# A mixture-of-experts layer's slot loop written out, and its indirect transfers without carriers

### What does this kernel compute?

```python
x = x + 0.5 * ffn(layernorm(x))        # 8 experts of 128 -> 512 -> 128, the best 2 for each token
x = x + attention(layernorm(x))
x = x + 0.5 * ffn(layernorm(x))

# ffn: w_full holds each token's two softmax weights, renormalised, 0 elsewhere
hid = silu(h @ Wg) * (h @ Wi)
acc = acc + hid @ Wo * we[:, None]      # summed over the experts
```

### What does the change do?

The loops over slots are written out turn by turn for all four engines, with constants in all waits; there are 39 slots and not 40; carriers, copies and the ring `row_now` are gone, the two indirect transfers take their offsets straight from `idx` and wait themselves; the wait for an earlier round's transfers goes with the ring; and POOL waits, ahead of the first mixture's fetches, until its own eight low parts are complete. The tables made in the routing have 39 columns. Attention is not touched.

```diff
-SLOTS = -(-(2 * TILES + E - 1) // 4) * 4
+SLOTS = 2 * TILES + E - 1
...
-            def copy_index(it, c):
-
-                j, r = slot_no(it, c), c % RING
-                pool.tensor_copy(out=row_now[:, r, :], in_=idx[:, ds(j, 1), :].rearrange("p a k -> p (a k)")).then_inc(q.row_now, 1)
-
-            def fetch(it, c):
-
-                j, r = slot_no(it, c), c % RING
-
-                wait(pool, q.stored[(c + 1) % 2], (slot_half_no(it, c + 1) - 3) * 16)
+            def fetch(j):
+
+                r = j % RING
 
                 wait(pool, q.xgT, j - RING + 1)
-                pool.wait_ge(q.row_now, j + 1)
-
-                pool.tensor_tensor(out=carrier[:, r:r + 1], in0=halves[:, 0, 0:1], in1=halves[:, 0, 0:1], op=ALU.add)
-                copy_index(it, c + 1)
                 pool.indirect_dma_start(xg[:, r, :], None, x_tok,
-                                        bass.IndirectOffsetOnAxis(ap=row_now[:, r, 0:1], axis=0)).then_inc(q.xg[r], 16)
-
-            def send(it, c):
-
-                j, r = slot_no(it, c), c % RING
+                                        bass.IndirectOffsetOnAxis(ap=idx[:, j, 0:1], axis=0)).then_inc(q.xg[r], 16)
+
+            def send(j):
 
                 pool.wait_ge(q.y, j + 1)
-                pool.tensor_tensor(out=carrier[:, RING + r:RING + r + 1], in0=halves[:, 0, 0:1], in1=halves[:, 0, 0:1],
-                                   op=ALU.add)
-                pool.indirect_dma_start(y_tok, bass.IndirectOffsetOnAxis(ap=row_now[:, r, 1:2], axis=0),
-                                        y_out[:, c % 2, :], None).then_inc(q.stored[c % 2], 16)
+                pool.indirect_dma_start(y_tok, bass.IndirectOffsetOnAxis(ap=idx[:, j, 1:2], axis=0),
+                                        y_out[:, j % 2, :], None).then_inc(q.stored[j % 2], 16)
...
-            if f == 1:
+            if f == 0:
+                pool.wait_ge(w_lo_done, E)
+            else:
                 pool.wait_ge(a_pv, 2 * TILES)
             ahead = RING - 3
-            copy_index(None, 0)
-            for c in range(ahead):
-                fetch(None, c)
-            for c in range(3):
-                fetch(None, c + ahead)
-                send(None, c)
-            with pool.Fori(0, SLOTS // RING - 1) as it:
-                for c in range(3, RING + 3):
-                    fetch(it, c + ahead)
-                    send(it, c)
-            for c in range(SLOTS - ahead, SLOTS):
-                send(None, c)
+            for j in range(ahead):
+                fetch(j)
+            for j in range(SLOTS):
+                if j + ahead < SLOTS:
+                    fetch(j + ahead)
+                send(j)
...
-            for c in range(-1, 4):
-                turn(None, c)
-            with eng.Fori(0, SLOTS // RING - 1) as it:
-                for c in range(4, 4 + RING):
-                    turn(it, c)
-            for c in range(SLOTS - 4, SLOTS + 2):
-                turn(None, c)
+            for c in range(-1, SLOTS + 2):
+                turn(c)
```

More of the change, by code:

```diff
@@ L39, in quarter_no, with uses @@
     return c // 4 if it is None else it + c // 4
[L42 to L52, removed]
+def uses(r, ring):
+    return len(range(r, SLOTS, ring))
 def wait(eng, sem, value):
@@ L119, in macaron_kernel @@
         halves = sb("halves", [P, 4, TILES])
-        carrier = sb("carrier", [P, 2 * RING])
         st6 = sb("st6", [P, TILES + 1, 6])
@@ L142, in macaron_kernel @@
         idx_f = sb("idx_f", [P, 2, SLOTS])
-        idx = sb("idx", [P, SLOTS + 1, 2], u32)
+        idx = sb("idx", [P, SLOTS, 2], u32)
         yg = sb("yg", [P, 2, 2, D])
@@ L241, in __init__ @@
                 self.xg = xg_sems
-                self.xg_base = 16 * (SLOTS // RING) * f
+                self.xg_base = [16 * uses(r, RING) * f for r in range(RING)]
                 self.stored = [sem(f"stored{r}_{f}") for r in range(2)]
                 self.gathered = [sem(f"gathered{r}_{f}") for r in range(2 + 2 * f)]
-                self.row_now, self.rows, self.hot, self.inv, self.idx = (
-                    sem(f"row_now_{f}"), sem(f"rows_{f}"), sem(f"hot_{f}"), sem(f"inv_{f}"), sem(f"idx_{f}"))
+                self.rows, self.hot, self.inv, self.idx = (
+                    sem(f"rows_{f}"), sem(f"hot_{f}"), sem(f"inv_{f}"), sem(f"idx_{f}"))
         ffn = [Phase(0), Phase(1)]
@@ L313, in sync_program @@
             for r in range(2):
-                sp.wait_ge(q.stored[r], 16 * SLOTS // 2)
+                sp.wait_ge(q.stored[r], 16 * uses(r, 2))
             for i in range(4):
@@ L684, in slots_act, with turn, slot_turns @@
             q = ffn[f]
[L686 to L689, removed]
+            def turn(j):
+                ok = lambda n: 0 <= n < SLOTS
+                if ok(j + 1):
                     act.wait_ge(q.xgT, j + 2)
                     wait(act, q.up, j)
-                    act.activation(xg_h[:, (c + 1) % 2, :], xg_p, ACT.Copy).then_inc(q.xgh, 1)
-                if ok(c):
+                    act.activation(xg_h[:, (j + 1) % 2, :], xg_p, ACT.Copy).then_inc(q.xgh, 1)
+                if ok(j):
                     act.wait_ge(q.gate, j + 1)
                     wait(act, q.h, j - 1)
-                    act.activation(s_act[:, c % 2, :], gate_p[c % 2], ACT.Silu).then_inc(q.silu, 1)
-                if ok(c - 2):
+                    act.activation(s_act[:, j % 2, :], gate_p[j % 2], ACT.Silu).then_inc(q.silu, 1)
+                if ok(j - 2):
                     act.wait_ge(q.outp, j - 1)
[L700 to L704, removed]
-            for c in range(-1, 4):
-                turn(None, c)
-            with eng.Fori(0, SLOTS // RING - 1) as it:
-                for c in range(4, 4 + RING):
-                    turn(it, c)
-            for c in range(SLOTS - 4, SLOTS + 2):
-                turn(None, c)
+                    wait(act, q.stored[j % 2], (j - 2) // 2 * 16)
+                    act.activation(y_out[:, j % 2, :], y_p, ACT.Copy).then_inc(q.y, 1)
+            slot_turns(turn)
+        def slot_turns(turn):
+            for c in range(-1, SLOTS + 2):
+                turn(c)
         def attention_act(act):
@@ L923, in route_dve @@
             dve.tensor_copy(low_row[:, :], MISC[:, SLOTS:2 * SLOTS])
-            dve.scalar_tensor_tensor(out=copy_no, in0=MISC[:, 0:SLOTS], scalar=0.0, in1=pad_no[:, :],
+            dve.scalar_tensor_tensor(out=copy_no, in0=MISC[:, 0:SLOTS], scalar=0.0, in1=pad_no[:, :, :].rearrange("p a r -> p (a r)")[:, 0:SLOTS],
                                      op0=ALU.is_equal, op1=ALU.mult)
@@ L952, in slots_dve, with turn @@
             q = ffn[f]
[L954 to L957, removed]
+            def turn(j):
+                ok = lambda n: 0 <= n < SLOTS
+                if ok(j + 1):
                     dve.wait_ge(q.xgh, j + 2)
-                    dve.tensor_tensor(xg_l[:, (c + 1) % 2, :], xg_p, xg_h[:, (c + 1) % 2, :].bitcast(f32),
+                    dve.tensor_tensor(xg_l[:, (j + 1) % 2, :], xg_p, xg_h[:, (j + 1) % 2, :].bitcast(f32),
                                       ALU.subtract).then_inc(q.xgl, 1)
-                if ok(c):
+                if ok(j):
                     dve.wait_ge(q.silu, j + 1)
@@ L964, in turn @@
                     wait(dve, q.hT, j - 1)
-                    dve.tensor_tensor(h_act[:, c % 2, :], up_p[c % 2], s_act[:, c % 2, :], ALU.mult).then_inc(q.h, 1)
-                if ok(c - 1):
+                    dve.tensor_tensor(h_act[:, j % 2, :], up_p[j % 2], s_act[:, j % 2, :], ALU.mult).then_inc(q.h, 1)
+                if ok(j - 1):
                     dve.wait_ge(q.hT, j)
                     wait(dve, q.outp, j - 2)
-                    dve.tensor_copy(hT_sb[:, (c - 1) % 2, :], hT_p[(c - 1) % 2]).then_inc(q.hTs, 1)
-            slot_turns(dve, turn)
+                    dve.tensor_copy(hT_sb[:, (j - 1) % 2, :], hT_p[(j - 1) % 2]).then_inc(q.hTs, 1)
+            slot_turns(turn)
         def attention_dve(dve, st):
@@ L1134, in slots_pe, with turn @@
             w_col = {}
[L1136 to L1141, removed]
+            def turn(j):
+                ok = lambda n: 0 <= n < SLOTS
+                if j % 4 == 0:
+                    lo, hi = max(j - 4, 0), min(j + 4, SLOTS)
                     _, vals_ = nc.values_load_multi_w_load_instructions(
-                        slot_w[0:1, ds(slot_no(it, lo), hi - lo)], engines=[mybir.EngineType.PE], min_val=0, max_val=WE * (E - 1),
+                        slot_w[0:1, lo:hi], engines=[mybir.EngineType.PE], min_val=0, max_val=WE * (E - 1),
                         skip_runtime_bounds_check_because="slot_w is min(., E - 1) * WE")
                     w_col.update(zip(range(lo, hi), vals_))
-                w_up, w_down = w_col.get(c), w_col.get(c - 2)
-                if ok(c):
+                w_up, w_down = w_col.get(j), w_col.get(j - 2)
+                if ok(j):
                     wait(pe, q.xgl, j + 1)
[L1149 to L1154, removed]
+                if ok(j + 1):
```

(17 more changed lines are left out.)

8 lines of the change are left out of this document (3 added, 5 removed).

### What does the profiler show before the change?

How to read it: one execution, slowest core, us unless ns; L and a number is a source line. 1 busy time by engine, 2 the same in 40 slices (tenths; PEclk the granted TensorE clock), 3 DMA queues, 4 the chain that set the end, 5 groups by cost and what they waited for, 6 DMA issues and landing times.

```text
span 625.6 us, 12482 instructions
## 1 busy us (share of the span) xinstructions
PE 518.0 (83%) x3412; PEld 357.7 (57%) x3413; DVE 394.0 (63%) x858; ACT 322.0 (51%) x618; POOL 304.6 (49%) x657
## 2 busy tenths in 40 slices
PE   6139999999349999999999999998731999999960
PEld 6028889898224544444445454442421788888850
DVE  4835555555238888888888888881048455555536
ACT  3723333333111488888888888879721433333310
POOL 6895888887511112222222222111422688888840
PEclk9999999999755699999999999999955899999995
DMA  7771111111143434444454444411220111111116
GB/s 237 238 207 31 47 44 47 43 46 42 44 99 78 90 83 109 105 110 120 114 139 109 108 111 99 103 30 27 56 62 5 35 44 47 46 42 46 46 39 192
DMA packets 108070, 51.95 MB, mean 83 GB/s; under 512 B 73152, under 2 KB 95040, under 8 KB 108032
## 3 DMA queue, kind: packets, MB, share of 16 engines
q1 hardware_dynamic: 101856, 40.48, 25.3%
q0 software_dynamic: 5120, 10.50, 5.3%
q10 hardware_dynamic: 1056, 0.52, 0.3%
HBM read 30.89 MB, written 20.58 MB: 82 GB/s over the span
## 4 chain that ended last, share of the span: by engine, by line
PE 58%; DVE 13%; POOL 8%; issue 7%; DMA 7%; ACT 4%; SPq 1%; POOLq 0%; DVEq 0%; ACTq 0%
PE S L1193 10%; PE MISC L1173 9%; PE PVB L1221 9%; DVE mx L1026 7%; PE ST L1164 5%; PE ST L1206 5%; PE S L1156 3%; PE S L1158 2%; PE S L1157 2%; PE ST L1156 2%; PE ST L1158 2%; PE ST L1157 2%; DMA y_tok<-big,row_now 2%; POOL w_exp L501 2%; ACT xn_v L671 2%
## 5 line engine op out<-in xcount | busy, mean ns | idle before, releaser
L1026 DVE TENSOR_REDUCE mx<-S 128x1 f32<-128x512 f32 x256 | 170.7, 682 | 33.8 <-PE S L1193 32.0
L725 ACT ACTIVATE big<-ST 128x1024 f32<-128x1024 f32 x128 | 130.3, 1021 | 25.7 <-PE ST L1206 24.0
L1193 PE MATMUL S<-stack,qz 128*128 128x512 f32 x256 | 123.1, 488 | 8.0 <-DVE mx L1026 3.3
L1193 PEld LDWEIGHTS S<-stack,qz 128*128 128x128 f32 x256 | 51.8, 204 | 78.2 <-DVE mx L1026 47.6
L965 DVE TENSOR_TENSOR big<-ST,big 128x512 f32<-128x512 f32 x80 | 55.3, 691 | 64.5 <-PE ST L1158 55.6
L536 POOL DMA_INDIRECT big<-x_tok,row_now x80 | 80.4, 1004 | 13.0 <-issue 13.0
L546 POOL DMA_INDIRECT y_tok<-big,row_now x80 | 79.9, 999 | 12.7 <-issue 11.4
L1173 PE MATMUL MISC<-w_exp,turned 128*128 x640 | 84.9, 276 | 1.4 <-ACT big L701 1.1
L1206 PE MATMUL ST<-stack,kz 128*128 128x512 f32 x256 | 82.4, 404 | 0.6 <-ACT big L725 0.2
L701 ACT ACTIVATE big<-MISC 128x128 f32<-128x128 f32 x80 | 22.2, 278 | 116.0 <-PE MISC L1173 116.0
L1173 PEld LDWEIGHTS MISC<-w_exp,turned 128*128 128x128 f32 x640 | 77.7, 192 | 2.2 <-issue 2.2
(11 more groups left out here) (163 smaller groups left out, 782.7 us busy)
## 6 DMA issues: line engine op xcount, KB each, us to landing
stack<-qk_hop SPq DMA_DIRECT2D x16, 512.0 KB, 4.1
qk_hop<-qk_hl SPq DMA_DIRECT2D x96, 64.0 KB, 2.0
big<-in_w_gate_up SPq DMA_DIRECT2D x8, 512.0 KB, 6.5
att_hop<-o_sb SPq DMA_DIRECT2D x16, 256.0 KB, 4.3
qz<-qk_hop SPq DMA_DIRECT2D x64, 48.0 KB
x_tok<-xn_v SPq DMA_DIRECT2D x8, 256.0 KB, 2.3
w_exp<-in_w_down SPq DMA_DIRECT2D x8, 256.0 KB, 6.4
yg<-y_tok SPq DMA_DIRECT2D x16, 128.0 KB, 2.2
```

The lines of the kernel that those rows point to most:

```text
L725: act.activation(prob[:, cp, b, :, :].rearrange("p c s -> p (c s)"), ST[k % 2][:, :], ACT.Exp, scale=HD ** -0.5).then_inc(a_exp, 1)
L1026: dve.tensor_reduce(mx[:, c % 2, u:u + 1], SB[u % 2][:, :], X, ALU.max).then_inc(a_max, 1)
L1193: pe.matmul(SB[u % 2][:, :], qz[:, b, P * ch:P * (ch + 1)], k_st(r), start=True, stop=True).then_inc(a_s, 1)
```

### What were the times without the change?

| | |
|---|---|
| time, median of 3 runs (lowest to highest) | 628.25 us (627.64 to 629.42) |
| the profiled execution: its own time, span of its instructions | 627.36 us, 625.6 us |
| PE, weight load, DVE, ACT, POOL busy | 518.0, 357.7, 394.0, 322.0, 304.6 us |
| granted clock of TensorE, mean | 0.914 |
| chain that ended last, by engine | PE 58%, DVE 13%, POOL 8%, issue 7%, DMA 7%, ACT 4% |
| the two slot stages, first to last transpose of a slot | 43.1 to 152.4 us and 484.7 to 595.9 us |
| attention between them | roughly 165 to 450 us |

### What did the forecast say?

POOL was taken to set the pace at 2.89 us a turn, PE only seeming to. Savings of 4.6 + 5.3 + 0.4 + 0.85 + 0.2 = 11.3 us off 628.25 gave 617.0 us, range 613 to 622.

### Faster or slower?

The kernel now needs 1.6% less time.

The changed kernel takes **617.44 us** (median of 4 runs, 615.72 to 618.81) against 627.94 of the kernel before beside it (626.25 to 629.42): a ratio of 0.9838, with a 95% interval of 0.982 to 0.9857. The profiled execution took 615.72 us with a span of 614.0; the one of before took 627.36 with 625.6. The 11.6 us between the two spans are what is followed here; the medians are 10.5 us apart, as the profiled execution is the fastest of the four.

A forecast was written before the change was run, and what follows sets the result against it.

The forecast's parts named there:

- The bound and the likeliest case: Slot stages: POOL sets the 2.89 us turn; without carriers and copies PE sets 2.82; 617.0 us, 70%.
- The first rival: POOL in the slot stages: transfers still need 2.89 us a turn, total 621.0 us; chance 14%.
- The second: Attention and second mixture: clock rises when it did though work comes earlier, more at half speed, 620 us; chance 8%.
- Slot and pace: Both mixtures: one turn fewer each and turns at 2.82 us, -4.6 and -5.3 us; 5.6 slot, 4.3 pace.
- The gap ahead of a transfer: On POOL, 0.01 plus 0.15 us of issue ahead of every transfer, a turn 2.32 us (2.02 to 2.86).
- The last send: End of each mixture: no carrier between result and send, -0.2 us each, -0.4 (0 to -0.7).
- What waits behind a send: Fetches queued on POOL behind a send still land in time, slack 1.3 us, so costed at nothing.
- First fetches: Start of each mixture: earlier without copy and carrier; first -0.2 us (0 to -0.56), second -0.85 (0 to -0.95).
- the added wait: POOL's wait for its low parts ahead of the first mixture's fetches costs 0.08 us of an issue.
- Constants in place of register values: Slot loops: PE hides the register work, as ten turns at 2.82 us include loop turns; nothing gained.
- the third rival: Written-out turns: code comes late and PE waits for instruction packets, +19.8 us, 636.8 us; chance 5%.

The follow-up runs named there:

- POOL alone: Kernel before (40 slots, loops on PE, ACT and DVE) with only POOL's fetches and sends changed: written out, no helpers; 622.44 us, ratio 0.9918.

### Why was the prediction right, and where it missed?

**The bound and the likeliest case: right.** POOL set the pace, and without carriers and copies PE does. POOL alone gives 5.5 us with the loops kept, the helpers put back take 7.2 away (3.0 of PE's waits for late fetches among them). The forecast for the time, 617.0, is met by 617.44, and the range held it. That it came so close is in part luck: the terms missed both ways, as the next paragraphs show, and of the 11.6 us some 1.9 lie in the stretches to slot 3, to slot 4 and through attention, which scatter as much between kernels that leave them alone. The medians are 10.5 us apart, where I had 11.3, and 0.3 of the difference is made up by the median of before, 627.94 and not the 628.25 that I took it off. The first rival (transfers still set the pace) is out: POOL waits 63.0 us for results, and turns are at 2.833 and not 2.89. The second (the clock keeps its own time) is out: both rises came earlier with the work.

**Slot and pace: 8.95 us and not 9.9.** The step that was mis-sized is the pace: I took 2.82 from ten turns with lead, and the turns are at 2.833. In the kernel with 40 slots and seven ahead one mixture goes at 2.83 and the other at 2.82, with the same code in both, so the 0.013 us are no cost of written-out turns. What chooses between the two is open. Over 69 turns they are 0.9 us, nearly the whole miss of this term. The slot itself was worth 7.1 us in the written-out kernels, some of it in late fetches, and 5.7 in those with loops (622.44 to 616.75), against 5.6 in my sum.

**The gap ahead of a transfer: 0.30 and not 0.16.** I took the 0.01 and 0.15 us of the earlier trace rows, where the helper in front had already waited. A transfer straight behind another needs 0.30. A turn costs POOL 2 x (0.98 + 0.30) = 2.56 us, inside my bounds (2.02 to 2.86), just above the 2.5 that I gave as a sign, and still below 2.83, which is why the miss cost nothing. The last send came 0.27 us after its result, where I had 0.2 (0.1 to 0.25 as a sign): 0.15 us a mixture are gained by the chain, 0.3 for both where I took 0.4.

**What waits behind a send, costed at nothing: right for the change, by a margin that I put too high.** I had 1.3 us of slack, with 5.21 us from the start of a down product to the landing; to the transpose that waits for the landing it is 5.54, and the slack is 1.0. Fetches between 52 and 150 us land after 2.4 to 3.4 us, and from a fetch's start to its transpose are 3.60 (53.29 to 56.89): none is late there. That is luck as well as lead: the kernel with forty slots has the same code and the same lead, there some fetches took 3.8 us and more, and PE waited for two.

**First fetches: -0.76 and -1.4, where I had -0.2 (0 to -0.56) and -0.85 (0 to -0.95).** In the second mixture the table's last column is ready 0.28 us before the fetch instead of 0.81, 0.53 us where I had 0.6. From there to slot 4's transpose another 0.86 went. The gap between the first two fetches is shorter (1.40 us, 1.59 before), but that this is the cause is not shown: the stretch takes 11.8 to 13.2 us in the kernels with POOL untouched and 11.8 to 13.1 in those with POOL's part of the change.

In the first mixture my step was wrong as it stands: the first fetch does not go out earlier, but 0.90 us after the low parts end, where it was 0.71. I had put the added wait at 0.08 us; in the kernel with the helpers back, which has that wait and the helpers, the distance is 1.04, so the wait costs some 0.33 us and the missing helpers give back 0.14. The transposes came 0.7 us earlier all the same, as that fetch landed after 3.9 us and not 5.0. It also did in the kernel with ACT and DVE alone written out, where POOL is untouched (slot 3 at 48.4 us), and the ten kernels put slot 3 anywhere from 48.4 to 49.5 us, so I don't put this down to the change. Nor the rest of the -0.91 from send to fetch: beside the 0.53 on the table's path, some 0.4 lies in attention and routing, in a stretch that differs by 1 us and more between kernels that leave it alone.

**"Constants in place of register values: nothing", and the third rival.** The net is right, one step in it was wrong. The rival had code come late to PE. It does not: with 28 packets and seven ahead there is no long turn. "Runtime: NRT & Kernel Launch" of the Trainium skill, Instruction fetch mechanics, says that code is refilled in 16 KiB blocks by the sequencer's own DMA queue and that crossings are mostly hidden; 27 packets that move 0.44 MB, and turns without PE's waiting for them, agree. But I took what is hidden for PE as free. An instruction packet travels on a DMA engine that fetches need too: one of 1.44 us, and a fetch that landed 1.5 us late; 5.0 to 5.3 us over the kernel where POOL is full and every fetch is just in time. The change brings 27 packets in place of 18 and hides them, because the same edit gives POOL 0.27 us a turn to spare and so 1.0 us of lead. For the written-out turns as a part by themselves I expected no change, and was wrong by 5 us. The same page of the Trainium skill says that kernels prefer full unrolling to branches where possible; that brings no time here, 616.75 us with loops and 617.44 without.

### What carries over to other kernels?

Read the pace as distance between turns, and look for the in-order queue that has no gap of that length; an engine shown 100% busy can be the one that is held up, and small helpers beside transfers count as much as the transfers. Before a big engine's loops are written out, compare the lead of the just-in-time transfers with the landing time plus one instruction packet (2.5 + 1.4 us here, against a lead of 3.6 in the change and of some 9 with seven slots ahead): with lead to spare it costs nothing, without it each packet of code that meets a transfer can stop the pipeline. Take a change that does several things apart by its edits: two of its parts can have opposite signs, as here -5.5 and +5.3 us.

### What did the runs show of the hardware?

- An instruction packet of 16 KB took 1.44 us (in the kernel with forty slots one of them took 1.5% of 16 x 5 us, 1.2 us). An indirect fetch that such a packet met 0.6 to 1.6 us after its start landed after 2.9 to 4.1 us in place of 2.6; one that came at another time did no harm (at most 2.8).
- An indirect transfer straight behind another starts 0.30 us after its end, 0.27 us after a result that it waited for, and takes 0.98 us of POOL; behind a carrier it took 1.00, with 0.15 us ahead of it. A send that waited for its result took no longer (0.98) than a fetch that did not.
- The same turns on PE run at 2.82 or at 2.83 us, steadily for a whole mixture, at a granted clock of 1.00 in both.
